# Weight transfers issued on another schedule over the steps of the first stage

## The diff under test

`weights_by(t)` tells how many of the 16 groups have been issued by the end of step t. Only its formula changes.

```diff
             def weights_by(t):
 
-                return max(0, t - 1 if t <= 5 else min(4 + (t - 5) * 3 // 2, 2 * E))
+                return max(0, 3 * t // 2 if t <= 5 else t + 2 if t <= 11 else min(13 + (t - 11) * 3 // 2, 2 * E))
```

## The computation

```python
def xattn(v, k, bias, x1, x2, num_heads):          # v = layernorm(x), x1 = x2 = ctx, H = 16 heads
    kv = vr[:, :, :, None, :] * x2r[:, :, None, :, :]
    y = irfft(rfft(kv, n=2 * L) * rfft(k, n=2 * L))[..., :L] + kv * skip
    return jnp.einsum('bhijl,bhil->bhjl', y, x1r)

def ffn(x, w_gate, w1, w3, w2):                    # E = 8 experts, the best two of each token
    probs = softmax(30 * tanh(x @ w_gate / 30))
    for e in range(E):
        h = silu(x @ w1[e]) * (x @ w3[e])          # w1, w3: 256 x 512, w2: 512 x 256
        out = out + h @ w2[e] * weights[:, e:e + 1]

x = x + xattn(layernorm(x), k, fside, ctx, ctx, 8)
x = x + ffn(layernorm(x), w_gate, w1, w3, w2)
```

## Where the time went without the edit

| what | value |
|---|---|
| time, median of 3 | 340.76 us (339.95 to 341.31) |
| the profiled execution: its time | 338.94 us |
| its span | 337.1 us |
| busy of that span: TensorE, VectorE, GpSimd, ScalarE | 95%, 65%, 52%, 52% |
| mean granted clock of TensorE | 0.993 of full |
| weight transfers: issued from, to | 26.6 to 103.3 us |
| moved in all | 40.02 MB |

### Its profile

How to read it: one execution, slowest core, us unless ns; L and a number is a source line. 1 busy time by engine, 2 the same in 40 slices (tenths; PEclk the granted TensorE clock), 3 DMA queues, 4 the chain that set the end, 5 groups by cost and what they waited for, 6 DMA issues and landing times.

```text
span 337.1 us, 6934 instructions
## 1 busy us (share of the span) xinstructions
PE 320.5 (95%) x1633; PEld 232.7 (69%) x1634; DVE 220.5 (65%) x533; ACT 174.2 (52%) x429; POOL 176.0 (52%) x152
## 2 busy tenths in 40 slices
PE   6999999999989998999999999999999999999970
PEld 6444555555455554578888888878888888888860
DVE  5989999999999995798999534323433433424320
ACT  2566766758544257588985344343343344344430
POOL 5788678999899966443233333323332331331331
PEclk9999999999999999999999999999999999999997
DMA  6656868999988224633332332232233313223000
GB/s 173 165 128 196 255 217 266 258 330 299 315 307 253 93 94 128 196 66 55 64 55 48 58 62 49 44 61 40 48 62 58 50 37 62 37 48 64 4 3 0
DMA packets 37899, 40.02 MB, mean 119 GB/s; under 512 B 5360, under 2 KB 32752, under 8 KB 37872
## 3 DMA queue, kind: packets, MB, share of 16 engines
q1 hardware_dynamic: 29712, 30.36, 31.7%
q0 software_dynamic: 7152, 8.43, 14.5%
q10 hardware_dynamic: 1008, 0.92, 1.0%
HBM read 26.14 MB, written 16.56 MB: 127 GB/s over the span
## 4 chain that ended last, share of the span: by engine, by line
PE 79%; DVE 7%; issue 5%; DMA 4%; SPq 2%; ACT 1%; POOLq 1%; POOL 0%; DVEq 0%; ACTq 0%
PE conv_ps L1373 30%; PE conv_ps L1242 18%; PE gate_ps L1437 5%; PE rank_ps L1437 5%; PE mix_ps L1413 5%; PE gate_ps L1441 3%; PE rank_ps L1441 2%; PE vc_ps L1290 2%; DVE mixT L870 2%; PE mix_ps L1221 1%; PE vc_ps L1211 1%; PE conv_ps L1351 1%; DMA kpad<-kzero 1%; PE gate_ps L1268 1%; PE mix_ps L1252 1%
## 5 line engine op out<-in xcount | busy, mean ns | idle before, releaser
L549 POOL DMA_INDIRECT out_dram<-ys,idx x39 | 62.4, 1599 | 127.2 <-DMA out_dram<-ys,idx 78.4
L1242 PE MATMUL conv_ps<-kv,toep 128*128 128x512 f32 x188 | 85.4, 597 | 0.0
L497 POOL TENSOR_TENSOR kv<-vcT 128x1024 f32<-128x1024 f32 x30 | 58.2, 1953 | 9.6 <-PE conv_ps L1242 7.1
L1373 PE MATMUL conv_ps<-W13h,xTh 128*128 (+1 forms) x140 | 58.8, 420 | 0.4 <-issue 0.2
L1242 PEld LDWEIGHTS conv_ps<-kv,toep 128*128 128x128 f32 x188 | 34.0, 190 | 34.0 <-issue 34.0
L1373 PE MATMUL conv_ps<-W13h,xTl 128*128 (+1 forms) x140 | 55.5, 396 | 0.0
L1373 PE MATMUL conv_ps<-W13l,xTh 128*128 (+1 forms) x140 | 55.3, 395 | 0.0
L1104 DVE TENSOR_TENSOR act<-act,conv_ps 128x512 f32<-128x512 f32 x34 | 23.3, 686 | 45.5 <-PE conv_ps L1373 45.5
L1121 DVE TENSOR_TENSOR gTl<-mix_ps,gTh 128x512 fp32r<-128x512 f32 x34 | 23.4, 689 | 40.0 <-ACT gTh L749 40.0
L864 DVE TENSOR_TENSOR z<-conv_ps,vcT 128x1024 f32<-128x1024 f32 x32 | 38.9, 1217 | 4.0 <-PE conv_ps L1242 3.9
L870 DVE TENSOR_REDUCE mixT<-z 128x128 f32<-128x1024 f32 x32 | 38.8, 1212 | 0.2
(11 more groups left out here) (203 smaller groups left out, 539.6 us busy)
## 6 DMA issues: line engine op xcount, KB each, us to landing
W<-in_L_ffn_w_dram SPq DMA_DIRECT2D x24, 512.0 KB, 6.2
xin<-regions SPq DMA_DIRECT2D x39, 129.0 KB, 2.0
kpad<-in_L_xattn_k_dram SPq DMA_DIRECT2D x16, 128.0 KB
toep<-kpad SPq DMA_DIRECT2D x16, 128.0 KB, 3.4
out_dram<-xn SPq DMA_DIRECT2D x16, 128.0 KB, 5.6
xr<-in_x_dram SPq DMA_DIRECT2D x14, 128.0 KB, 3.8
cr<-in_ctx_dram SPq DMA_DIRECT2D x14, 128.0 KB, 3.5
regions<-filler SPq DMA_DIRECT2D x12, 129.0 KB, 3.4
```

The source lines that it names most:

```text
L497: pool.tensor_tensor(kv[:, h % 2, m], v.unsqueeze(2).to_broadcast([P, B, NH, NH]), c.unsqueeze(3).to_broadcast([P, B, NH, NH]), ALU.mult). ...
L549: pool.indirect_dma_start(out=out_rows, out_offset=bass.IndirectOffsetOnAxis(ap=idx[q4][:, :], axis=0), in_=ys[q][:, :], in_offset=None, b ...
L1242: mm = pe.matmul(conv_ps[m][:, c * 512:(c + 1) * 512], toep[:, h % 3, (m - n) * P:(m - n + 1) * P], kv[:, h % 2, n].rearrange("p b j i -> ...
L1373: mm = pe.matmul(bank, x_part[:, m, :], w_part, start=(m == 0 and w_part is high and x_part is xTh), stop=(m == LB - 1 and x_part is xTl))
```

## Expected

The prediction took TensorE to bound the convolution steps of some 7.2 us up to about 122 us. It summed 340.76 us less about 0.2, plus nothing, to 340.5 us, range 339.2 to 342.2 us.

## Timing with the edit

Run time stayed within half a per cent, down by 0.45%.

With the change the kernel takes 338.49 us (median of 18 runs, 337.53 to 341.37), where the kernel before, timed beside it, took 340.76 us (338.09 to 342.68, 18 runs). The ratio is 0.9955, with a 95% interval of 0.9934 to 0.9976: about 1.5 us faster, between 0.8 and 2.2 us. The change is real and small. The median by itself lies 0.7 us under the stated range; the ratio times 340.76 us gives 339.2 us, its lower edge.

A forecast was written before the change was run, and what follows sets the result against it.

The forecast's parts named there:

- the stated range: Whole kernel: 339.2 to 342.2 us around a forecast of 340.5 us.
- the change adds and removes no work: Convolution steps: of 16 weight groups, two or three are taken ahead by one to three steps, nothing else.
- the end of the weights is on no path: Last group: issued at about 103.3 us, lands at most 10.7 us later, first reader at 122.7 us; gain nothing.
- the fuller early steps cost nothing: Steps 1 to 6 carry 6.0 MB instead of 3.5; ScalarE's idle 4.6 of 15 us hides a wait or two.
- The way to slower: Bursts of 1.5 MB in steps 2 and 4 delay x, ScalarE waits 3.1 us twice, half reaches convolutions: 344 us; slower by over 0.5%: 0.09.
- ScalarE's wait for a row of x shrinks by most of it: The 3.11 us wait ending at 88.19 us, behind queued weights, should shrink by most of it.
- TensorE's long wait of 1.14 us: For VectorE's sum over mixT, not ScalarE's row; VectorE busy 11.68 of 12 us in 95:107 with its own work.
- at most a few tenths come back: TensorE loses 1.24 us in 95:107; at most a few tenths return, counted as about 0.2 us.
- the half per cent that was thought likely: Whole kernel: a time within 0.5% of the kernel before, chance 0.79; faster by over 0.5% had 0.12.
- TensorE did not wait for ScalarE's rows: TensorE was said not to have waited for ScalarE's 3.11 us wait for x, which ended at 88.19 us.

The follow-up runs named there:

- late half of the change alone: Against the kernel before: weight groups as before up to step 5, four at once in step 6, then as in the changed kernel; 341.55 us, ratio 1.0001.
- early half of the change alone: Against the kernel before: groups as in the changed kernel up to step 5, none in 6 and 7, as before from step 8; 340.08 us, ratio 0.9949.

## Looking back

### Why the prediction was right in direction and short in size

The main cause: in an ordinary execution of the kernel before, loads of x for the last heads land late, above all the last one (issued in step 10, behind the weights of steps 7 to 9). ScalarE is late with the variance of that head (`ve`), GpSimd waits for it and starts its next product `kv` late, and a small instruction of VectorE (`past`, 32 elements) does not end before that product does. In that execution it took 1.87 us, after the change 0.48 us. VectorE has no slack there, so its sums come later by as much, and TensorE waits for them. The change thins out the weights ahead of those loads. The proof that the late x is the source is the kernel in which only x of the last four heads was loaded one step earlier and the weights kept their old order: it took 339.53 us, ratio 0.9952 (0.9921 to 0.9984), and the change 0.9955 (0.9934 to 0.9976). Putting two groups of weights behind the last load of x instead of ahead gave 0.9967 (0.9936 to 0.9998). Crowding the late steps further gave 1.0057 (1.0031 to 1.0083). The way from the late x to TensorE through GpSimd and VectorE is read from the traces; no kernel was run in which only the small instruction was moved.

VectorE runs two such small instructions beside GpSimd's products in these steps, `full_s` and `past`. The steps are timed from the second to the last skip product (us, one execution each):

| kernel | `full_s` | `past` | steps |
|---|---|---|---|
| after the change | 0.13 | 0.48 | 98.78 |
| x of the last heads one step earlier | 0.13 | 0.48 | 98.79 |
| two groups put behind the last x | 0.13 | 0.47 | 98.74 |
| before, quick execution | 0.13 | 0.91 | 99.20 |
| before, ordinary execution | 0.57 | 1.87 | 100.60 |
| late half of the change alone | 1.22 | 0.47 | 100.54 |
| early half of the change alone | 0.13 | 1.23 | 101.08 |
| more weights in the late steps | 1.24 | 0.15 | 102.99 |

In the first five rows the two instructions account for the difference in the steps to 0.04 us. In the sixth they give 1.08 of 1.76 us; the rest is a wait of 0.67 us that an earlier late x had caused. In the last two the clock fell as well, and in the last one TensorE's wait of 2.42 us for ScalarE's rows was on the path.

Point by point:

- That the change adds and removes no work, and that the end of the weights is on no path, held: the last group is issued at 102.7 us, lands at most 7.4 us later and is first read at 122.1 us.
- That the fuller early steps cost nothing held. With a DMA share of 1.03 in 35 to 50 us TensorE is busy for all 15 us. The way to slower, late loads of x after the bursts of steps 2 and 4, did not come about.
- That ScalarE's wait for a row of x shrinks by most of it held: from 3.11 to 0.75 us.
- The step that failed: that TensorE's long wait of 1.14 us is for VectorE's sum, that VectorE is busy with work of its own, and that so at most a few tenths come back, summed as 0.2 us. The measured gain is about 1.5 us. The wait was for VectorE, but VectorE's time was not all its own work: it held 0.91 us for `past`, 0.43 us more than after the change, because GpSimd's product was late, and that was late through ScalarE and x. The stretch from 95 us on, from which VectorE's load was read, begins after this instruction (92.17 to 93.08 us).
- The size was missed for a second reason: the traced execution was 1.8 us quicker than the median one. For that execution "a few tenths" is right, 0.42 us in the steps. In a second profile of the same kernel, an ordinary execution, x came 0.98 us later and the steps cost 1.82 us more than after the change. The ratio stays within the half per cent that was thought likely, at 0.45%, with an interval up to 0.66%: that is in part luck.
- TensorE did not wait for ScalarE's rows in the first trace, as the prediction says, but by 0.05 us only, and in the ordinary execution it waited 0.93 us for them. That wait cost nothing: TensorE stood still another 1.13 us for VectorE right after it, and VectorE had waited for nobody. It costs once x is later still, as in the kernel with more weights in the late steps.
- The account of the gain: the steps give 0.4 us (quick) to 1.8 us (ordinary), and the measured 0.8 to 2.2 us overlap that. Of the 1.82 us, 1.6 show as TensorE's idle time (2.64 us in its waits for mixT and the rows in the ordinary execution, 1.04 us after).
- A part may come by way of the clock. TensorE's mean granted clock was 0.988 of full or less in 14 of the 67 executions of the kernel before that were timed together with the experiments; those averaged 342.6 us, the others 341.2 us. Among the 18 of the changed kernel the lowest was 0.989. By these, about 0.2 times 1.4, or 0.3 us, of the mean is that, an estimate; which waits these executions had is not traced.

"TensorE: Matmul & The Clock Gate" in the Trainium skill, Part 1, has it that the slow clock is the default and activity releases it; the traces agree in that, in these steps, the clock fell to 0.50 only after a stretch with idle time, and was back at 1.00 while TensorE worked without a gap. "DMA: Bandwidth & Descriptors" in the Trainium skill, under Queues, rings and completion order, says that each DMA engine takes the descriptors of one ring in order. The run that moved only x is in line with it, without showing the order inside a ring: x issued one step earlier, under the same load of weights, removed a wait of 3.1 to 4.1 us.

What stays open: each kernel's trace is one execution, or two for the kernel before, and what follows the last skip product took from 219.5 to 221.9 us in them, for reasons that no run here looked into. Of the 2.6 us between the two profiles of before, 1.4 us lie in the steps and as much behind them. The kernel with x earlier also has a seventh buffer for x, which was not tried without the earlier loads. The early half of the change (two weight-free steps, 6 and 7, then the old crowd) also gave 0.9949 (0.9924 to 0.9974), though its traced execution shows a wait of 3.42 us for x, is one of three of nine with a low mean clock, and is no shorter in the steps than before; that a smaller backlog at the start of the crowd is the reason was read from its DMA shares and not tried by itself.

### What to carry to other kernels

A busy engine is not always at work of its own: compare the duration of the same small instruction between executions, and where it differs, look for what ends with it on the other engines. Where an engine waits twice in a row, the first wait costs nothing if the one waited for in the second had no pause itself; follow the chain that ended last before naming a wait the cause. Where an operand is ready only 0.05 us before it is read, the next execution may wait for it, and a traced execution that is quicker than the median hides such things. A small load that an engine needs next must not be queued behind bulk that nobody needs yet; issuing the small one earlier was worth the same here as spreading the bulk. A test that moves a burst to another step measures the burst's new place too, so move it to where no small load follows.

### What the runs showed of the hardware

A VectorE instruction of 8 or 32 elements (`full_s`, `past`) ended 0.03 to 0.06 us after GpSimd's product `kv` that was under way, in all ten places of the eight traces where it took over 0.4 us, and lasted up to 1.87 us; where no product was under way `past` took 0.15 us. The profile counts that time as VectorE busy. VectorE's large products `z` took 1.20 to 1.23 us beside GpSimd's and were not stretched.

TensorE's clock fell to half (0.50 of full, 1.2 of 2.4 GHz) after idle gaps of which the longest single one was 2.42 us in one kernel and 1.14 us in another. In the second the table by stretch shows it right behind the gap:

```profile
96.00:98.00 2.00, 0.86 (x8) 0.68 (x7) 2.00 (x4) 0.67 (x2) 1.98 (x2) 1.00 0.99 346
98.00:100.00 2.00, 2.00 (x8) 1.20 (x9) 2.00 (x4) 0.40 (x2) 2.00 (x2) 0.78 0.87 320
100.00:102.00 2.00, 2.00 (x3) 0.66 (x2) 1.68 (x11) 0.30 (x2) 1.83 (x3) 0.50 0.36 114
102.00:104.00 2.00, 2.00 (x5) 0.90 (x4) 0.52 (x5) 0.00 (x0) 1.17 (x3) 0.86 0.20 70
```

The kernel before had gaps of 0.93 and 1.13 us in the same place in its ordinary execution and kept the full clock: gaps of this size went with a fall in one execution and not in another.
